# Bias products of layer 2's projections on 128 rows instead of 40

### What is the reference?

```python
# x: (2, 1024, 512)
x = layernorm(x + local_attention(x, Wq, Wk, Wv, Wo))     # layer 1: 16 heads of 128, block-diagonal mask
# layer 2: 128 tokens of each batch are picked by a router score
scores = einsum('btd,d->bt', x, w_router)
idx = sort(top_k(scores, 128))
sel = x[b, idx].reshape(256, 512)
h = rms_norm(sel, ln1_w)
q = (h @ wq + bq).reshape(256, 16, 128)                   # the biases of this change
kk = (h @ wk + bk).reshape(256, 8, 128)
v = (h @ wv + bv).reshape(256, 8, 128)
# rotary embedding, causal attention, wo, residual, rms_norm, silu MLP (512 -> 2048 -> 512), gate
out = x.at[b, idx].set(gated)
return layernorm(x + out)
```

### What was edited?

The bias product contracts over all 128 partitions: `ub` and `unit_row` get 128 rows, and the memset, the copy into `ub` and the addition of two pieces of the identity that makes `unit_row` write 128 rows. Column r of the two pieces holds a one in rows r and 32 + r alone, so that the rows from 40 on are zeros in `unit_row`; they are zeros in `ub` too. The low parts are made as before.

```diff
-        ub = carve(slot2 + 3 * D, 4 * HD)[0:BIAS_ROWS]
+        ub = carve(slot2 + 3 * D, 4 * HD)
...
-        unit_row = sb("unit_row", [BIAS_ROWS, 8], F32R)
+        unit_row = sb("unit_row", [P, 8], F32R)
...
-                    hi_part(ub, work[1][0:BIAS_ROWS, :], "ubias")
+                    hi_part(ub, work[1][:], "ubias")
...
-                    e.memset(work[1][0:BIAS_ROWS, :], 0.0).then_inc(*V_.inc("ubraw", "zero"))
+                    e.memset(work[1][:], 0.0).then_inc(*V_.inc("ubraw", "zero"))
...
-                    e.tensor_tensor(unit_row[:], ident[0:BIAS_ROWS, 0:8], ident[0:BIAS_ROWS, LO_ROW:LO_ROW + 8], ALU.add
+                    e.tensor_tensor(unit_row[:], ident[:, 0:8], ident[:, LO_ROW:LO_ROW + 8], ALU.add
```

### What does the profiler show before the change?

One profiled execution on the slowest core, in us unless ns is written; L12 is line 12 of the kernel. 1 busy time (PEld: TensorE's weight loads), 2 busy tenths in 40 slices (PEclk: granted clock), 3 DMA queues, 4 the chain that ended last, 5 costly groups with the idle time before them and its releaser, 6 DMA issues.

```text
span 1293.8 us, 19096 instructions
## 1 busy us (share of the span) xinstructions
PE 1267.4 (98%) x7356; PEld 1091.0 (84%) x7356; DVE 784.0 (61%) x2189; ACT 600.5 (46%) x1424; POOL 244.2 (19%) x218
## 2 busy tenths in 40 slices
PE   9999999999999999999999999999999999999897
PEld 8898989898989898987789898989898985546696
DVE  5556565656665656667676766565655579744243
ACT  5544445454444444545544444444444443525353
POOL 2101111111111110224220202020201106100154
PEclk9999999999999999999999999999999999999899
DMA  6101101010101012013320100200010135582253
GB/s 203 34 17 33 34 33 33 30 37 20 47 17 50 33 50 65 17 41 115 109 95 17 49 18 13 75 33 34 27 32 26 35 123 177 190 287 96 88 190 138
DMA packets 62443, 89.34 MB, mean 69 GB/s; under 512 B 3264, under 2 KB 36032, under 8 KB 62352
## 3 DMA queue, kind: packets, MB, share of 16 engines
q1 hardware_dynamic: 61936, 86.82, 20.2%
q0 software_dynamic: 416, 1.31, 0.3%
HBM read 79.20 MB, written 8.91 MB: 68 GB/s over the span
## 4 chain that ended last, share of the span: by engine, by line
PE 89%; DVE 5%; ACT 3%; DMA 1%; issue 1%; POOL 0%; SPq 0%; POOLq 0%; ACTq 0%
PE proj L1008 42%; PE y L1008 13%; PE s L1008 10%; PE o L1008 9%; PE tp L1097 6%; PE proj L1016 4%; PE s L1016 2%; DVE arena L1492 2%; ACT arena L1288 1%; PE o L1016 1%; ACT prob L1326 1%; DVE products L1608 1%; DVE prob L1527 1%; DVE yacc L1579 1%; DMA late<-rope,position 1%
## 5 line engine op out<-in xcount | busy, mean ns | idle before, releaser
L1008 PE MATMUL proj<-arena 128*128 128x256 f32 (+1 forms) x3408 | 623.8, 332 | 2.9 <-DVE arena L1492 2.8
L1008 PEld LDWEIGHTS proj<-arena 128*128 128x128 f32 x3408 | 521.0, 190 | 60.0 <-DVE arena L1492 4.5
L1326 ACT ACTIVATE prob<-prob,stat 128x384 f32<-128x384 f32 (+1 forms) x256 | 151.0, 590 | 428.9 <-DVE stat L1527 428.9
L1808 POOL TENSOR_TENSOR arena<-wraw,arena 128x1024 fp32r<-128x1024 f32 x75 | 181.9, 2434 | 826.2 <-ACT arena L1288 826.2
L1492 DVE TENSOR_TENSOR arena<-proj,arena 128x512 fp32r<-128x512 f32 (+1 forms) x256 | 142.5, 557 | 267.6 <-ACT arena L1288 264.9
L1008 PE MATMUL y<-arena 128*128 128x512 f32 x810 | 210.7, 395 | 0.3 <-DVE yacc L1579 0.3
L1492 DVE TENSOR_TENSOR arena<-tp,arena 128x384 fp32r<-128x384 f32 (+2 forms) x258 | 134.7, 522 | 100.8 <-ACT arena L1288 100.5
L1008 PE MATMUL o<-arena 128*128 128x256 f32 (+2 forms) x960 | 194.6, 322 | 0.0
L1008 PE MATMUL s<-arena 128*128 128x384 f32 (+2 forms) x870 | 191.1, 333 | 2.2 <-DVE arena L1492 2.1
L1288 ACT ACTIVATE arena<-proj 128x512 fp32r<-128x512 f32 (+1 forms) x256 | 124.1, 485 | 114.9 <-PE proj L1008 111.9
L1008 PEld LDWEIGHTS y<-arena 128*128 128x128 f32 x810 | 146.6, 188 | 24.8 <-DVE yacc L1579 0.7
(11 more groups left out here) (158 smaller groups left out, 691.1 us busy)
## 6 DMA issues: line engine op xcount, KB each, us to landing
wraw<-in_L_attn_Wv SPq DMA_DIRECT2D x16, 512.0 KB, 3.3
wraw<-in_L_attn_Wo SPq DMA_DIRECT2D x16, 512.0 KB, 3.7
late<-in_L_ffn_wq SPq DMA_DIRECT2D x16, 512.0 KB, 6.4
late<-in_L_ffn_wo SPq DMA_DIRECT2D x16, 512.0 KB, 4.7
wraw<-in_L_attn_Wq SPq DMA_DIRECT2D x15, 512.0 KB, 3.3
wraw<-in_L_attn_Wk SPq DMA_DIRECT2D x15, 512.0 KB, 3.4
yacc<-in_L_attn_hidden_states SPq DMA_DIRECT2D x16, 256.0 KB, 3.1
y_dram<-yacc SPq DMA_DIRECT2D x16, 256.0 KB, 3.1
```

What stands on the lines that cost most here:

```text
L1008: ins = e.matmul(out_ap, l[a], r[b], start=first and i == 0 and j == 0, stop=final and i == n - 1 and j == 2, skip_group_check=skip)
L1326: e.activation(prob[s][:, 0:n], prob[s][:, 0:n], ACT.Exp, bias=stat[:, 4 * s + 1:4 * s + 2], scale=-1.0, accum_out=stat[:, 4 * s + 2:4 * s ...
L1808: e.tensor_tensor(lo, wraw[n % RAW_SLOTS][:], hi.bitcast(F32), ALU.subtract).then_inc(*G_.inc("wsplit", n, "lo"))
```

### What were the times without the change?

| what | us |
|---|---|
| median of three runs | 1296.34 |
| profiled execution, its own time | 1295.61 |
| its span | 1293.8 |
| PE busy in the span | 1267.4 (98%) |
| PEld, DVE, ACT, POOL busy | 1091.0, 784.0, 600.5, 244.2 |
| bias products (L1196) | 16, of 0.49 each; the first at 1078.2, the last at 1182.4 |
| PE busy from 1080 to 1100 / 1100 to 1120 / 1120 to 1140 | 19.19 / 20.00 / 18.70 |
| DVE busy in the same three stretches | 19.25 / 17.24 / 9.67 |
| PE busy from 1140 to 1160 / 1160 to 1185 / 1185 to 1210 | 19.86 / 25.00 / 23.98 |
| granted clock of PE from 1060 to 1210 | 1.00 |

### Did it help?

Change in run time: -0.37%.

The changed kernel takes 1290.48 us (median of six runs, 1289.18 to 1291.36) against 1295.9 us for the kernel before (six runs, 1293.37 to 1297.28). The ratio is 0.9963, with a 95% interval of 0.9953 to 0.9973: 4.8 us less by the ratio (3.5 to 6.1 by its interval), 5.4 by the medians. The span of the profiled execution went from 1293.8 to 1288.1 us.

A forecast was written before the change was run, and what follows sets the result against it. TensorE was taken to bound the kernel where the change acts. Batch 1's 3.0 us and batch 0's about 1.3 sum to 4.3 us: 1296.3 - 4.3 = 1292.0 us, between 1289.5 and 1295.0.

The forecast's parts named there:

- The 0.38 us per product: At each of 16 bias products: 0.42 - 0.23 = 0.19 plus 1.91 - 1.72 = 0.19 us given back, 6.1 us in all.
- neither the type nor the stride of zero does it: Bare loads at the bias product come from 128 rows to 40 and back; if stride 0 with fp32r, 1296.3 us.
- the taller memset, copy and addition cost nothing: Making the bias operands: the 128-row memset, copy and addition take no longer, as they have the same columns.
- batch 1's eight products pay in full: Batch 1's eight bias products, on the chain, give 8 x 0.38 = 3.0 us.
- batch 0 gives only about 1.3 us: Batch 0's last six bias products could give 2.3 us; beyond the prefix's 1.25 us wait VectorE bounds it, so about 1.3.
- written off with the second: Batch 0's first two bias products lie where VectorE's comparisons and sums hold the chain; no gain was counted for them.
- The danger that was named: Reloads fall on batch 1's gather, which lands some 7 us later, making 1299 us; chance of a slower kernel 0.03.

### Why was the prediction right, and which step of it missed?

**The main cause.** A product over 40 rows between products over 128 rows lays two weight loads bare, its own and that of the next 128-row product. That took 0.19 + 0.19 us of TensorE (0.19 + 0.15 where a transpose follows) at 14 of the 16 bias products (the first two wait for VectorE and matter little), and it goes when the product reads 128 rows. With the arrays on 128 rows and the product alone put back to 40 rows, the kernel took 1295.89 us against 1295.7 for the kernel before. With the product on 128 rows it takes 1290.48, against 1295.9 beside it.

**The 0.38 us per product was right.** The chain gives 0.23 us instead of 0.42 to the bias product, and 1.72 instead of 1.91 to the four products behind it. The stretch from layer 2's first transposes (L1205) to the gather of batch 1 (the transfer that fetches its picked tokens) holds six of them and came out 2.22 us shorter; the one from batch 1's transposes (L1179) to the end of its attention holds eight and came out 3.01 us shorter. That is 0.370 and 0.376 us for each, a little under 0.38 because four of the fourteen have a transpose behind them, which got only 0.15 us shorter.

**That neither the type nor the stride of zero does it was right.** The changed product keeps both and runs at full pace. What does it is narrower than "another number of rows than the neighbours": with 72 rows the kernel took 1290.93 us and the product 0.23, with 64 rows in batch 1 the product took 0.42 there. Two 40-row products in a row took 0.65 us together, so the price is paid on going from one kind to the other and back, not for each short product. By the Trainium skill, TensorEngine Tiling (Array Packing), Available Configurations, the row tilings have 64 or 32 rows, so that 40 rows fit the 64-row one and 72 rows only the untiled array. By the Trainium skill, TensorEngine Tiling (Array Packing), Key Properties, changing the tiling mode drains TensorE. The traces agree with both: 40 and 64 rows show an idle time of 0.76 us before the load, 72 and 128 rows 0.24. They don't show the mode itself, so that the number of rows picks it is inferred from this border. The Trainium skill, TensorE: Matmul & The Clock Gate, section LDWEIGHTS (loading the stationary operand), says that a load takes as long whatever the number of rows; the loads here took 0.182 us on 40 rows and 0.190 on 128, so the rows change when a load can start, and hardly how long it is.

**That the taller memset, copy and addition cost nothing was right.** The memset took 0.485 us on 40 rows and on 128, the copy 0.621 and 0.626, the addition 2.30 and 2.29, and the kernel with these alone on 128 rows kept its time.

**That batch 1's eight products pay in full was right:** 3.0 us was forecast for the stretch to the end of attention, and 3.01 was measured.

**That batch 0 gives only about 1.3 us missed.** The prediction took the 1.25 us for which VectorE waited at the prefix (a small product of TensorE near the end of batch 1's token choice) as all the room there was, with VectorE's own work bounding the token choice beyond it. The stretch from L1205 to the gather gave 2.22 us, all that its six products had, and VectorE still waited 1.24 us at the prefix. The step took one wait at the end of a stream for the stream's whole slack. Earlier in it VectorE had waited another 2.8 us for TensorE's scores and projections of batch 0, and these waits shrank to 0.9 us. The profile before already had the answer: in its chain of work every piece from 1086.88 to 1128.46 us is TensorE's, as it is from 1140 to 1209, where the prediction let batch 1's products pay in full. With 128 rows in batch 0 and 64 in batch 1 the stretch to the gather took 39.90 us, against 39.89 in the changed kernel and 42.11 before, so this gain doesn't hang on batch 1. The step was 0.9 us short (2.2 against 1.3). The forecast of 4.3 us less lies 1.1 under the 5.4 between the medians and 0.5 under the 4.8 of the ratio, whose interval holds it, so the times alone would not have shown the miss.

Another 0.14 us came with the first bias product, which the prediction had written off with the second. It waits for VectorE, so its own load is bare before and after, but the load behind it was bare as well: the two transposes there fill 0.22 us of the chain after the change and filled 0.36 before (below, first before, then after). The second one's saving was lost in TensorE's wait for VectorE ahead of L1205, which went from 0.81 to 1.01 us.

```profile
1078.72 0.36 PE o L1148 x2
```

```profile
1077.96 0.22 PE o L1148 x2
```

**The danger that was named didn't come.** As the strongest way to a slower kernel, reloads of the places in SBUF where the weights lie (their homes) were to fall on the gather of batch 1 and delay it by some 7 us. The gather's last transfer took 6.77 us against 6.64. SyncE (the engine that issues the reloads) issued a group of them at 1119.32 instead of 1122.43 us, 3.11 earlier, and the gather too started 3.11 earlier. Both follow TensorE's work here, so they moved together and met as before.

**The MLP kept the time it was given.** It took 75.16 us against 74.88. In the four other kernels run, which have the same MLP, it took 74.09 to 74.86 us, so 0.28 us is no more than it varies by, and the gain wasn't eaten by it. Its start ran at the lower clock in all of them.

### What carries over to other kernels?

A small product that rides among 128-row products should read 72 rows or more, with zeros in the rest if need be: at 40 and at 64 rows it laid two loads of up to 0.19 us bare, at 72 and 128 none, and the zeros cost neither TensorE nor the engines that write them anything here. This was run for one form only, an fp32r product of 512 columns from row 0 on, between f32 products. Where products must be short, keep them together, as the second of two cost only 0.23 us. When an engine off the chain is asked how much of a saving it lets through, count all its waits on the faster engine along the stretch, and not the last one alone, and look whose work the chain is made of there.

### What did the runs show of the hardware that was not expected?

The end of the penalty lies between 64 and 72 rows, and it is as large at 64 rows as at 40 (0.42 us for the product in both). The profile before showed only that 40 rows have it; that 72 rows might be free was one of two theories.

The granted clock of TensorE fell to about half at the start of the MLP in every profiled execution, after TensorE had stood idle for 3.3 and then 1.4 us for the norm between attention and MLP. In some executions it also fell near 1080 us, after TensorE had waited 2.1 us for the bias operands; in the kernel before and in the changed one it had waited as long, and the clock stayed at 1.00. The windows of the kernel before, then those of the kernel with the product alone on 40 rows (us, busy time and instructions of PE, PEld, DVE, ACT and POOL, granted clock, DMA share, GB/s):

```profile
1078.00:1082.00 4.00, 3.77 (x17) 2.56 (x17) 3.73 (x13) 1.52 (x4) 1.62 (x6) 1.00 0.38 131
...
1212.00:1216.00 4.00, 2.31 (x12) 2.10 (x13) 1.97 (x4) 1.88 (x2) 0.00 (x0) 0.69 0.00 0
1216.00:1220.00 4.00, 4.00 (x20) 4.00 (x20) 0.00 (x0) 0.15 (x1) 0.00 (x0) 0.50 0.00 0
```

```profile
1078.00:1082.00 4.00, 3.73 (x12) 2.94 (x13) 2.56 (x9) 0.38 (x1) 1.58 (x6) 0.63 0.45 131
...
1212.00:1216.00 4.00, 1.38 (x5) 1.00 (x6) 1.78 (x3) 1.65 (x2) 0.28 (x1) 0.52 0.02 4
```

0.50 is the lower of the two levels, 1.2 GHz. With the clock down near 1080 us, the six products of y there filled 2.57 us instead of 1.40, and the stretch from L1564 to L1205 took 12.89 us (1088.10 - 1075.21) against 11.72. This happened in all four experiments' profiled executions (12.51 to 13.31 us for that stretch) and in neither of the first two, with 40 rows, with 72 and with 128. So the rows don't bring it; what does stays open. The stretches between fixed instructions keep it apart from the change.
